# Dense layer of a two-block network: half of the down projection in three bf16 products, with the gelu applied twice

### Which function is being tuned?

```python
def _L0_ffn_ref(x, rW, rb, W1, b1, W2, b2, sW1, sb1, sW2, sb2):
    xf = x.reshape(-1, D)
    sh = _gelu(jnp.einsum('td,sdh->sth', xf, sW1) + sb1[:, None, :])
    shared = jnp.einsum('sth,shd->std', sh, sW2) + sb2[:, None, :]
    shared = shared.mean(axis=0)
    gates = xf @ rW + rb
    # top 2 of 8 gates -> softmax -> w, zero for the other experts
    h = _gelu(jnp.einsum('td,edh->eth', xf, W1) + b1[:, None, :])
    y = jnp.einsum('eth,ehd->etd', h, W2) + b2[:, None, :]
    # shared + the sum of y weighted by w
```

### What does the change do?

Of the four hidden tiles of an expert, tiles 0 and 1 (SPLIT_C = 2) go another way. ScalarE applies the gelu to them twice from the same PSUM bank, once into a bf16 tile `hid_hi` and once into the fp32 tile `hid`; GpSimd subtracts the two into a bf16 tile `hid_lo`; and `down` takes three bf16 products (high weight x high hidden, low x high, high x low). Tiles 2 and 3 keep their fp32 products and come first in `down`. The down weights of tiles 0 and 1 are loaded apart and split into bf16 parts by GpSimd in the projection phase, beside the up weights.

```diff
@@ -48,6 +48,7 @@
 K_PARTS = (0, 1, 0, 1, 2, 0)
 HID = 512
 HC = HID // P
+SPLIT_C = 2
 NE = 8
 NSH = 2
 HALF = S // 2
@@ -121,7 +122,9 @@
         rows = sb("rows", [1, P + NE])
         lam_in = sb("lam_in", [1, 4 * DH])
         up_hi, up_lo = sb("up_hi", [P, NE + NSH, HID], BF16), sb("up_lo", [P, NE + NSH, HID], BF16)
-        down_w = sb("down_w", [P, NE + NSH, HC, D])
+
+        down_w = sb("down_w", [P, NE + NSH, HC - SPLIT_C, D])
+        down_hi, down_lo = [sb(f"down_{x}", [P, NE + NSH, SPLIT_C, D], BF16) for x in ("hi", "lo")]
         up_b = sb("up_b", [P, NE + NSH + 1, HC])
         router_w = sb("router_w", [P, NE])
         down_b = sb("down_b", [NE, D])
@@ -492,8 +495,10 @@
         edge_prod, edge = sb("edge_prod", [P, S], F32, proj_scope), sb("edge", [P, S], F32, proj_scope)
 
         up_w = sb("up_w", [P, NE + NSH, HID], F32, proj_scope)
+        down_s = sb("down_s", [P, NE + NSH, SPLIT_C, D], F32, proj_scope)
         proj_scope.close()
-        ffn_loads = [(up_w[:, :, :], a["up_w"]), (down_w[:, :, :, :], a["down_w"]), (up_b[:, :, :], a["up_b"]),
+        ffn_loads = [(up_w[:, :, :], a["up_w"]), (down_w[:, :, :, :], a["down_w"][:, :, SPLIT_C:HC]),
+                     (down_s[:, :, :, :], a["down_w"][:, :, 0:SPLIT_C]), (up_b[:, :, :], a["up_b"]),
                      (router_w[:, :], a["router_w"]), (down_b[:, :], a["down_b"])]
 
         p_init = sem("p_init")
@@ -638,13 +643,15 @@
         def proj_pool(g):
             def split_weights(e, count):
 
-                ones = ones_col[:, :].broadcast_to([P, HID])
                 at = slice(e, e + 1) if isinstance(e, int) else bass.ds(e, 1)
                 up_parts = [x[:, at].rearrange("p e n -> p (e n)") for x in (up_hi, up_lo, up_w)]
-                hi_e, lo_e, whole_e = up_parts
-                nc.gpsimd.tensor_tensor(hi_e, whole_e, ones, ALU.mult).then_inc(weight_parts.sem, 1)
-                g.wait_ge(weight_parts.sem, weight_parts.at(2 * count + 1))
-                nc.gpsimd.tensor_tensor(lo_e, whole_e, hi_e, ALU.subtract).then_inc(weight_parts.sem, 1)
+                down_parts = [x[:, at].rearrange("p e c d -> p (e c d)") for x in (down_hi, down_lo, down_s)]
+                for i, (hi_e, lo_e, whole_e) in enumerate((up_parts, down_parts)):
+                    width = HID if i == 0 else SPLIT_C * D
+                    nc.gpsimd.tensor_tensor(hi_e, whole_e, ones_col[:, :].broadcast_to([P, width]), ALU.mult
+                                            ).then_inc(weight_parts.sem, 1)
+                    g.wait_ge(weight_parts.sem, weight_parts.at(4 * count + 2 * i + 1))
+                    nc.gpsimd.tensor_tensor(lo_e, whole_e, hi_e, ALU.subtract).then_inc(weight_parts.sem, 1)
 
             g.wait_ge(load_ffn, 16 * len(ffn_loads))
 
@@ -1324,6 +1331,8 @@
         w_t, w_kept = fsb("w_t", [NE, S]), fsb("w_kept", [NE, S])
         w_all = fsb("w_all", [P, NE, S])
         hid = [fsb(f"hid{i}", [P, HC, S]) for i in range(2)]
+        hid_hi = [fsb(f"hid_hi{i}", [P, SPLIT_C, S], BF16) for i in range(2)]
+        hid_lo = [fsb(f"hid_lo{i}", [P, SPLIT_C, S], BF16) for i in range(2)]
         term = [fsb(f"term{i}", [P, S]) for i in range(2)]
         moe = fsb("moe", [P, S])
         vx1 = fsb("vx1", [P, HG, NB, GH, 32])
@@ -1339,6 +1348,7 @@
         q1_stored, k1_stored = Count("q1_stored"), Count("k1_stored")
         up_ready = Count("up_ready")
         gelu_done = Count("gelu_done")
+        hid_low = Count("hid_low")
         down_done = Count("down_done")
         weighted = Count("weighted")
         summed = Count("summed")
@@ -1643,6 +1653,12 @@
                 g.wait_ge(summed.sem, summed.at(NE * b + i - NSH))
                 nc.gpsimd.tensor_tensor(moe[:, :], moe[:, :], term[i % 2][:, :], ALU.add).then_inc(summed.sem, 1)
 
+            def split_hidden(b, i):
+                for c in range(SPLIT_C):
+                    g.wait_ge(gelu_done.sem, gelu_done.at(NX * HC * b + HC * i + c + 1))
+                    nc.gpsimd.tensor_tensor(hid_lo[i % 2][:, c, :], hid[i % 2][:, c, :], hid_hi[i % 2][:, c, :],
+                                            ALU.subtract).then_inc(hid_low.sem, 1)
+
             def split_k(b):
                 g.wait_ge(f3_dve.sem, f3_dve.at("k", b))
                 g.wait_ge(k1_stored.sem, k1_stored.at(stack_dmas * b))
@@ -1650,6 +1666,7 @@
 
             def both(b, ahead, behind):
                 for i in range(NX):
+                    split_hidden(b, i)
                     if i == 2 and ahead is not None:
                         den_merge(ahead)
                     if i > NSH:
@@ -1674,6 +1691,8 @@
                 act.wait_ge(down_done.sem, down_done.at(NX * b + i - 1))
                 for c in range(HC):
                     act.wait_ge(up_ready.sem, up_ready.at(NX * HC * b + HC * i + c + 1))
+                    if c < SPLIT_C:
+                        nc.scalar.activation(hid_hi[i % 2][:, c, :], bank[c][:, :], ACT.Gelu, bias=up_b[:, EXPERTS[i], c:c + 1])
                     nc.scalar.activation(hid[i % 2][:, c, :], bank[c][:, :], ACT.Gelu,
                                          bias=up_b[:, EXPERTS[i], c:c + 1]).then_inc(gelu_done.sem, 1)
 
@@ -1742,10 +1761,17 @@
 
                     pe.wait_ge(f1_dve.sem, f1_dve.at("keep_w", b))
                     nc.tensor.matmul(out_ap, down_b2[:, :], w_kept[:, :], start=False, stop=False)
-                for c in range(HC):
+                for c in range(SPLIT_C, HC):
                     pe.wait_ge(gelu_done.sem, gelu_done.at(NX * HC * b + HC * i + c + 1))
-                    mm = nc.tensor.matmul(out_ap, down_w[:, EXPERTS[i], c, :], hid[i % 2][:, c, :], start=(c == 0 and i != 1),
-                                          stop=(c == HC - 1 and i != 0))
+                    nc.tensor.matmul(out_ap, down_w[:, EXPERTS[i], c - SPLIT_C, :], hid[i % 2][:, c, :],
+                                     start=(c == SPLIT_C and i != 1), stop=False)
+                for c in range(SPLIT_C):
+                    pe.wait_ge(hid_low.sem, hid_low.at(SPLIT_C * (NX * b + i) + c + 1))
+                    hi, lo = hid_hi[i % 2][:, c, :], hid_lo[i % 2][:, c, :]
+                    w_hi, w_lo = down_hi[:, EXPERTS[i], c, :], down_lo[:, EXPERTS[i], c, :]
+                    nc.tensor.matmul(out_ap, w_hi, hi, start=False, stop=False)
+                    nc.tensor.matmul(out_ap, w_lo, hi, start=False, stop=False)
+                    mm = nc.tensor.matmul(out_ap, w_hi, lo, start=False, stop=(c == SPLIT_C - 1 and i != 0))
                 mm.then_inc(down_done.sem, 1)
 
             def project_out(b):
```

### What did one profiled run look like?

The page is one execution under the profiler, slowest core; times in us unless marked ns, Lnnn a source line. Parts: engine busy times, 40 slices in busy tenths (PEclk is TensorE's granted clock), DMA queues, the critical chain, the costliest instruction groups (busy, mean ns, idle before and its releaser), DMA issues.

```text
span 2499.4 us, 42298 instructions
## 1 busy us (share of the span) xinstructions
PE 1980.2 (79%) x12378; PEld 1001.9 (40%) x12378; DVE 1402.6 (56%) x3387; ACT 1161.6 (46%) x2094; POOL 823.4 (33%) x941
## 2 busy tenths in 40 slices
PE   2645159999999999999489999999983898983666
PEld 1222015555555555555234444444431444441222
DVE  2644256766766676766234343443424888885673
ACT  1423044544444444545245545556441666663444
POOL 1222236766666666776211222212223000000000
PEclk9767559999999999999789999999995999997888
DMA  4344345555555455554111312233213333332110
GB/s 173 114 147 144 135 102 103 102 117 109 110 108 109 96 121 110 104 117 84 48 57 62 104 45 90 72 102 103 80 47 84 86 82 83 88 78 72 59 59 26
DMA packets 159930, 233.44 MB, mean 93 GB/s; under 512 B 21708, under 2 KB 97366, under 8 KB 158358
## 3 DMA queue, kind: packets, MB, share of 16 engines
q1 hardware_dynamic: 159766, 231.45, 36.4%
HBM read 121.31 MB, written 76.20 MB: 79 GB/s over the span
## 4 chain that ended last, share of the span: by engine, by line
PE 53%; DVE 12%; issue 11%; SPq 7%; POOL 6%; ACT 6%; DMA 4%; DVEq 1%; POOLq 0%; ACTq 0%
PE max L1747 10%; SPq L375 5%; PE exp L958 3%; PE outsum L1968 3%; PE maxdiag L1035 3%; PE max L999 2%; PE max L1001 2%; DMA qs_d<-part_q 2%; PE max L1938 2%; POOL prob L1203 2%; PE exp L1726 1%; PE exp L947 1%; PE expdiag L1726 1%; PE expdiag L1727 1%; PE exp L1728 1%
## 5 line engine op out<-in xcount | busy, mean ns | idle before, releaser
L1106 DVE CUSTOM_DVE_ANT_0 junk<-exp,mask_main 128x512 bf16<-128x512 f32 x320 | 212.7, 687 | 186.3 <-PE exp L978 151.5
L1265 ACT ACTIVATE prob<-max 128x512 f32<-128x512 f32 x320 | 187.4, 597 | 278.1 <-PE max L1001 275.4
L1747 PE MATMUL max<-hid,down_w 128*128 128x512 f32 x640 | 294.4, 604 | 4.1 <-ACT hid L1677 3.3
L1001 PE MATMUL max<-qx,kt 113*128 113x128 bf16 (+1 forms) x1184 | 216.6, 242 | 0.0
L999 PE MATMUL max<-kx,tx 128*128 128x128 bf16 (+1 forms) x1184 | 215.5, 243 | 0.0
L1171 POOL TENSOR_TENSOR a_full<-rot_c,rot_s 128x512 f32<-128x512 f32 x128 | 161.4, 1272 | 157.4 <-DVE rot_s L1094 157.2
L1644 POOL TENSOR_TENSOR moe<-moe,term 128x512 f32<-128x512 f32 x64 | 81.4, 1272 | 352.3 <-DVE term L1543 344.9
L1747 PEld LDWEIGHTS max<-hid,down_w 128*128 128x128 f32 x640 | 121.7, 193 | 151.4 <-issue 129.8
L1265 ACT ACTIVATE prob<-expdiag 128x512 f32<-128x512 f32 x192 | 115.7, 603 | 138.6 <-PE expdiag L1001 138.6
L425 ACT ACTIVATE ln_squared<-ln_centered 128x512 f32<-128x512 f32 x48 | 30.2, 630 | 292.6 <-DVE ln_centered L442 292.6
L1203 POOL TENSOR_TENSOR prob<-prob,prob_diag 128x512 f32<-128x512 f32 x128 | 162.5, 1269 | 10.7
(11 more groups left out here) (309 smaller groups left out, 4657.5 us busy)
## 6 DMA issues: line engine op xcount, KB each, us to landing
kt<-ks_d SPq DMA_DIRECT2D x32, 576.0 KB, 8.3
vx_d<-vx SPq DMA_DIRECT2D x16, 1024.0 KB, 4.9
qx<-a_hi SPq DMA_DIRECT2D x128, 128.0 KB, 4.2
o_d<-out_sb SPq DMA_DIRECT2D x64, 256.0 KB, 2.1
w_all<-w_d SPq DMA_DIRECT2D x8, 2048.0 KB, 10.0
qs_d<-part_q SPq DMA_DIRECT2D x96, 128.0 KB
ks_d<-part_k SPq DMA_DIRECT2D x96, 128.0 KB
qx<-qs_d SPq DMA_DIRECT2D x32, 384.0 KB, 5.0
```

What stands on the lines that cost most here:

```text
L1001: return nc.tensor.matmul(dst[:, cols], kt3[k][0:MAX_ROW + 1, (UP if up else LOW)[f], h, j0:j0 + P], qx[k][0:MAX_ROW + 1, up, h, i_lo:i_hi ...
L1106: ve.tensor_tensor_reduce(out=junk[ring][:, :], in0=src[:, :], in1=mask_main[:, ib, :], scale=1.0, scalar=-3.0e38, op0=ALU.add, op1=ALU.ma ...
L1265: nc.scalar.activation(prob[(k + jb) % 3][:, h, :], exp_ring[((GH + 1) * jb + h) % 3][:, :], ACT.Exp, scale=SCALE).then_inc(h0_exp_used.se ...
L1747: mm = nc.tensor.matmul(out_ap, down_w[:, EXPERTS[i], c, :], hid[i % 2][:, c, :], start=(c == 0 and i != 1), stop=(c == HC - 1 and i != 0))
```

### How long did it take before?

| | before |
|---|---|
| median of 3 runs | 2500.25 us (2499.66 to 2503.45) |
| the profiled execution | 2501.16 us, span 2499.4 us |
| granted TensorE clock, mean | 0.907 of full speed |
| busy: TensorE products / weight loads | 79% / 40% |
| busy: VectorE / ScalarE / GpSimd | 56% / 46% / 33% |
| dense phase, 1400 to 1850 us: TensorE / VectorE / ScalarE / GpSimd, us per 50 us | 46.3 to 50.0 / 12.1 to 25.6 / 22.6 to 31.6 / 6.4 to 15.5 |

### Did it help?

Run time stayed within half a per cent, up by 0.45%.

| | before | after |
|---|---|---|
| median | 2500.25 us (2498.52 to 2505.64, 5 runs) | 2513.8 us (2509.7 to 2515.66, 5 runs) |
| ratio of the means to before | | 1.0045, 95% interval 1.0029 to 1.0062 |
| the profiled execution | 2501.16 us, span 2499.4 us | 2515.66 us, span 2513.7 us |

What follows compares the result with a forecast made beforehand. The prediction took TensorE to set the dense part's pace, though not everywhere. 34 us gained, 17 void behind chains, 10 added by ScalarE and 12 by the overlap made 5 us slower: 2505 us, range 2482 to 2526.

Steps and rivals of the forecast that it cites:

- Half of the products' gain is void: Three bf16 products for one fp32 in `down`: 34 us gained over 160 replaced, about half (17) lost behind chains.
- chains that do not shorten: Layer norm to hid, VectorE's way to the next element's x, and the element's end (router chain, experts' weights): 17 us lost.
- the places that the prediction named: Behind the layer norm (TensorE idle 2.62 us), between fourth and sixth expert (waiting on VectorE for x), and the element's end.
- ScalarE adds 10 us: Once per element, behind the layer norm, two more gelus lie on the path to hid: 1.3 us later, 10 us in all.
- GpSimd adds 12 us through VectorE: GpSimd's 160 subtractions (200 us) overlap VectorE's chain and slow it: 1 to 2 us per element, 12 us.
- The weights' split costs nothing: Splitting the down weights falls early, where GpSimd has room; nothing was counted for it.
- The sum: 34 us gained, 17 void, 10 added by ScalarE, 12 by the overlap: 5 us slower; chance of slower 0.52.

### Why the prediction of a slower kernel was right, and where its terms were off

**The main cause.** The cheaper products gained, and the two steps that make their operands took it all back, each on its own. With three bf16 products but neither a second gelu nor a subtraction the kernel took 2481.2 us against 2498.7 before. The second gelu alone brought it to 2505.5 us, the needed subtraction alone to 2504.4 us, both to 2513.8 us (2500.25 before, measured along). Neither engine was full: TensorE waited for one tile at fixed places in each element, and the added step stood ahead of just that tile. With as many gelus put behind the four needed ones the time was 2481.9 us, that of the kernel without them.

**Half of the products' gain is void: right.** The prediction counted 34 us saved, 17 of them lost behind chains that do not shorten. The products alone gained 17.5 us. A steady element shrank by 2.1 us instead of 4.3, while the last element, between whose experts no steps of a next one stand, gave all of its 4.2 us. Part of the agreement is luck. At the places that the prediction named TensorE's waits did take up the gain: behind the layer norm 3.04 us instead of 2.62, for the next element's x and the head before it 0.4 us that had not been there. But another 0.5 us per element went to TensorE's clock, which the prediction left out: the first `up` behind that wait ran wholly or in part at half rate (products 0.43 us apart instead of 0.22) in five of six steady elements instead of three. That is some 4 of the 17 us.

**ScalarE adds 10 us: right in kind, less than half in size.** The prediction priced the second gelu at one place per element, 1.3 us behind the layer norm. With the second gelu and no subtraction the kernel was 24 us slower than without both. At the place named, behind the layer norm of the next element, TensorE waited 3.62 us before the ninth expert's `up` instead of 3.04, 0.6 us more and not 1.3, and that `up` then ran longer at half rate, 1.0 us more in the mean of six elements. The larger price was at the element's end: there `down` begins with tile 2, whose gelu now comes behind four of tiles 0 and 1. TensorE waited 2.10 us instead of 1.52 and then made two fp32 products in 3.29 us instead of 1.82, so the stretch from the ninth expert's `down` to the transposes of the router's weights took 10.2 us instead of 7.9. More of the 4.1 us per element is thus lower clock than waiting: these two waits grew by 1.2 us, the products behind them took 2.5 us more, and TensorE's mean granted clock over four elements was 0.94 instead of 0.98. The load itself was free, as the gelus put behind show.

**GpSimd adds 12 us through VectorE: the mechanism was right, a second one was missing.** With the subtractions made from tiles at rest and read by nobody, the kernel took 2488.7 us, 7.5 us more than without them. TensorE waited 1.9 us per element for the next element's x instead of 0.2, since two of VectorE's operations on the way to it took 1.53 us instead of 0.69. The prediction had put such overlaps at 1 to 2 us per element, 12 us; at this place they are 1.7 us, but part of that was made up later in the element. It did not price the wait for the result at all: with the subtraction needed, and one gelu, the kernel took 2504.4 us, some 16 us more again. The wait that stands out in the trace, 2.0 us in the seventh expert's `down`, was not the price: it took the place of the 3.0 us before the ninth `up`, which came only 0.3 us later. The larger part was at the end of each element, where GpSimd reaches the last subtractions behind an addition that has waited for VectorE's weighing. There TensorE waited for them twice, 0.6 and 0.7 us, and the stretch from the ninth `down` to the transposes took 9.6 us instead of 7.9.

**The weights' split costs nothing: right.** The dense phase started 1.4 us earlier than before, and in none of the six further kernels, which all split the weights too, later than before.

**The sum.** 5 us slower were forecast, 13.5 measured, inside the range. The term that was too small is that of the two added steps, put at 22 us: together they cost 31 us (13.5 slower than before with them, 17.5 faster without), each alone 23 to 24. The gelu's price at the element's end and the wait for the subtraction's result were the parts left out. They do not add up, mainly because both hold TensorE at the same place, the end of the element: the stretch from the ninth expert's `down` to the transposes takes 7.9 us with neither, 10.2 with the gelu, 9.6 with the subtraction and 9.8 with both (means of six elements). The rest of what they share lies mostly in the ninth expert's `up`, which takes 3.9, 4.9, 3.5 and 3.4 us in the same order, by how much of it runs at half rate. That the two share so much is luck for the forecast: 31 us against 22 is nearer than 24 against 10 or 23 against 12.

**What did not hold as the one cause.** GpSimd's program order was the first suspect, for after the change TensorE's only large new wait, 18.1 us over four elements, was for the low part. With the subtractions moved ahead of the additions that wait vanished, but steady elements took 78.51 us against 78.11: the waits for x, for the weighing and for ScalarE took its place. Only in the last element, where nothing took its place, did the move give the time back, 61.3 us instead of 65.6. Why TensorE's clock fell behind some waits and not behind others is open; what the traces show of it stands at the end.

### What carries over to other kernels?

A cheaper product pays only if its operands are made off the path: count where the consumer waits for the maker's last tile, not how busy the maker is. ScalarE took 160 more gelus for nothing when they stood behind the needed ones; ahead of them they cost 24 us. A wait that the trace names can hide others that end just before it; take it away and see what the consumer waits for next. And compare several elements of a trace, not one: equal elements of one kernel here differ by 1.7 us.

### What did the runs show of the hardware?

VectorE's operations with two inputs in SBUF, and an fp32 tensor_scalar from SBUF to SBUF, took somewhat over twice their time beside GpSimd's subtraction. VectorE's groups over four elements, first with the change, then with the second gelu and no subtraction (busy us, mean ns | idle before):

```profile
L466 DVE TENSOR_TENSOR rest_q<-qu,part_q 128x512 f32<-128x512 f32 x4 | 6.1, 1527 | 0.1
L453 DVE TENSOR_SCALAR xn<-ln_normed,modn 128x512 f32<-128x512 f32 x4 | 5.1, 1263 | 0.1
```

```profile
L466 DVE TENSOR_TENSOR rest_q<-qu,part_q 128x512 f32<-128x512 f32 x4 | 2.8, 691 | 0.1
L453 DVE TENSOR_SCALAR xn<-ln_normed,modn 128x512 f32<-128x512 f32 x4 | 2.2, 547 | 0.1
```

GpSimd's own subtraction suffered less: half of the 160 took 1157 ns or less, the longest 1607 ns. The Trainium skill, SBUF — State Buffer, section "Who interferes with whom", says that a VectorE instruction with two SBUF inputs contends with a GpSimd instruction that reads SBUF, that one in a two-port mode contends with GpSimd too, and that whichever issues first holds the shared ports for its whole instruction while the other is blocked. By that rule, the trace agrees for VectorE: in the change's timeline rest_q, 0.69 us by itself, begins at 1607.74, inside the first of two subtractions that take 3.16 us from 1607.12 on, and ends at 1609.27, some 0.6 us after that first one is done.

TensorE's rate fell to half after some of the waits and not after others. In the kernel before, eighth to ninth expert, the products are first 0.22 us apart and then 0.43 us. The granted clock is 0.50 from 1626.6 to 1629.8 us, the lower of the two levels (1.2 GHz), and 1.00 from 1630 us on:

```profile
1625.39 0.39 PE L1726 MATMUL exp<-h_hi,up_hi 128*128 128x512 bf16 x1 [2.62 <-ACT hid L1677]
1625.62 0.38 PE L1727 MATMUL exp<-h_hi,up_lo 128*128 128x512 bf16 x1
...
1627.31 0.63 PE L1727 MATMUL expdiag<-h_hi,up_lo 128*128 128x512 bf16 x1
1627.73 0.63 PE L1728 MATMUL expdiag<-h_lo,up_hi 128*128 128x512 bf16 x1
```

In the element before this one, whose wait was also 2.62 us, all twelve products of the same `up` kept their 0.22 us: 2.6 us in place of 4.1. The 2.10 us wait with the second gelu was followed by half rate, the 1.52 us wait with neither was not. In the six steady elements before the change this `up` took 2.6 us three times and 4.1 to 4.3 us three times, so the same wait's price differs by up to 1.7 us between elements of one kernel. That the spread of several microseconds between executions comes from this is likely but not shown: one execution of each kernel was traced.
